# VectorE's work reordered, the expert up projection produced already turned, and eleven TensorE products whose results are not read

### What is the reference?

```python
# x, ctx: (32, 64, 128); S = 64, 16 heads of 8, 8 experts, 2 per token
x = x + spectral_attention(layernorm(x), ctx)   # FFTs over S, quaternion products of q, k, v, inverse FFT
x = x + ffn0(layernorm(x))
x = x + attention1(layernorm(x), ctx, ctx, mask)
x = x + ffn1(layernorm(x))

# ffn0 (8 experts, hidden 128, and a shared one)
shared = silu(x @ sh_up_w + sh_up_b) @ sh_down_w + sh_down_b
scores = softmax(xf @ gate_w.T); topk_w, topk_i = top_k(scores, 2); topk_w /= sum(topk_w) + 1e-20
h = silu(einsum('nd,edh->neh', xf, up_w) + up_b)
ye = einsum('neh,ehd->ned', h, down_w) + down_b
y = einsum('ned,ne->nd', ye, comb) + shared

# attention1
scores = einsum('bhqd,bhkd->bhqk', Q, K) * DK ** (-0.5)
attn = softmax(where(mask == 0, -inf, scores))
out = einsum('bhqk,bhkd->bhqd', attn, V) @ Wo.T + bo

# ffn1 (8 experts, hidden 512)
h = gelu(einsum('nc,ech->enh', xf, w1), approximate=False)
y = einsum('enh,ehc->enc', h, w2)
out = einsum('ne,enc->nc', comb, y)
```

### What was edited?

Three parts. First, VectorE's order in the spectral stage and in ffn0: norms two groups ahead stand around the query and key product; the second norm of groups 0 and 1 comes after both products; the softmax of the router is split in a first part (largest logit and differences) and the rest, and the second half's is done at units 10 and 13 in place of unit 17. TensorE's turns, logits and keys and ScalarE's copies move to match, and the logits go to another PSUM bank. Second, in ffn1 the weights w1 are now the stationary side: four products of 128 columns write the hidden values already turned, Gelu writes them to SBUF, and the four transposes with VectorE's copy of 512 columns are gone. VectorE copies the expert's w1 (128 x 512) into a ring of four buffers instead. Third, eleven products whose results nobody reads: two of 512 columns in each of attention steps 0 and 1, and seven of 384 columns in step 8.

```diff
@@ -36,6 +36,8 @@
 ET = (TOP * TOK + NE * (P - 1)) // P
 SKIP = 2 * TOP * TOK
 NX = 8
+KEEP_AT, KEEP = 8, 7
+NW = 4
 ROUND = 1.5 * 2.0 ** 23
 LN_EPS = 1e-5
 TOP_EPS = 1e-20
@@ -45,7 +47,7 @@
 HG = NG // 2
 UNITS = NE0 * NG
 ORDER = (NE,) + tuple(range(NE))
-NORMS = [(0, 0), (0, 1), (0, 2), (1, 0), (0, 3), (1, 1), (1, 2), (1, 3), (2, 0), (2, 1), (2, 2), (2, 3),
+NORMS = [(0, 0), (0, 1), (0, 2), (0, 3), (1, 0), (1, 1), (1, 2), (1, 3), (2, 0), (2, 1), (2, 2), (2, 3),
          (3, 0), (3, 1), (3, 2), (3, 3)]
 
 
@@ -174,11 +176,11 @@
         def tiles_at(at, n, shape):
             return arena[:, at:at + n * shape].rearrange("p (u k) -> p u k", u=n)
 
-        eh = tiles_at(0, 2, HC1 * P)
-        ehT = tiles_at(2 * HC1 * P, 2, HC1 * P)
-        ex = tiles_at(4 * HC1 * P, NX, D)
-        exT = tiles_at(4 * HC1 * P + NX * D, 2, D)
-        ey = tiles_at(4 * HC1 * P + (NX + 2) * D, 4, D)
+        w1_now = tiles_at(0, NW, HC1 * P)
+        ehT = tiles_at(NW * HC1 * P, 2, HC1 * P)
+        ex = tiles_at((NW + 2) * HC1 * P, NX, D)
+        exT = tiles_at((NW + 2) * HC1 * P + NX * D, 2, D)
+        ey = tiles_at((NW + 2) * HC1 * P + (NX + 2) * D, 4, D)
         Y = shared[:, 0:NC * D].rearrange("p (c t d) -> p c t d", c=TOP, t=NT)
 
         lmax = sb("lmax", [P, NT])
...
@@ -549,9 +550,8 @@
                         last = copy(left[:, g % 2, c, :].rearrange("p (t d) -> p t d", d=QD),
                                     q_b[:, :].rearrange("p (t c d) -> p c t d", c=4, d=QD)[:, c])
                     last.then_inc(q_copied, 1)
-                if j == 12:
-                    copy_turned(0, 0)
-            copy_turned(0, 1)
+                if j in (13, 14):
+                    copy_turned(0, j - 13)
 
             def copy_shares(g):
                 act.wait_ge(combT_ready, g + 1)
@@ -587,16 +587,17 @@
                 nc.scalar.activation(hid[:, i % 2, :], up_b[i % 2][:, :], ACT.Silu, bias=upb0_s[:, e:e + 1]).then_inc(hid_ready, 1)
                 if rank_no in (2, 4) and g % HG == rank_no // 2 - 1:
                     copy_shares(g)
-                if i == 8:
+                if i == 4:
                     copy_turned(0, 2)
-                if i in (10, 11, 14, 15):
-                    copy_whole((10, 11, 14, 15).index(i), side_b)
-                if i == 12:
+                if i in (8, 10, 12, 14):
+                    copy_whole((i - 8) // 2, side_b)
+                if i == 7:
                     copy_turned(0, 3)
+                if i == 11:
+                    exp_logits(1, NT // 2, NT)
                 if i == 17:
                     act.wait_ge(crow_ready, 1)
                     copy(crow[:, :], side_b[:, 0:D]).then_inc(crow_copied, 1)
-                    exp_logits(1, NT // 2, NT)
                 if i in (22, 24):
                     copy_turned(1, (i - 22) // 2)
                 if i in (23, 25):
@@ -656,8 +657,8 @@
                     copy_exT(i + 1)
                 act.wait_ge(eh_up, i + 1)
                 if i >= 2:
-                    act.wait_ge(ehT_ready, i - 1)
-                nc.scalar.activation(eh[:, i % 2], eup_b[i % 2][:, :], ACT.Gelu).then_inc(eh_ready, 1)
+                    act.wait_ge(ey_down, i - 1)
+                nc.scalar.activation(ehT[:, i % 2], eup_b[i % 2][:, :], ACT.Gelu).then_inc(eh_ready, 1)
             for g in range(NG):
                 act.wait_ge(Y_loaded[g], 16 * TOP)
                 for t in range(g * GT, (g + 1) * GT):
@@ -776,22 +777,33 @@
 
             norm_stats(0, 1)
             norm_apply(0, 1)
-            query_key_product(0)
-            value_product(0)
-            for g in range(1, NG - 1):
-                norm_stats(0, g + 1)
-                norm_apply(0, g + 1)
+            for g in range(2):
+                norm_stats(0, g + 2)
                 query_key_product(g)
+                norm_apply(0, g + 2)
                 value_product(g)
-                add_attention(g - 1)
-                dve.wait_ge(att_added, g)
-                norm_stats(1, g - 1)
-                norm_apply(1, g - 1)
-
-            def route(k, f, eps, lo, hi):
+            add_attention(0)
+            dve.wait_ge(att_added, 1)
+            norm_stats(1, 0)
+            add_attention(1)
+            dve.wait_ge(att_added, 2)
+            norm_stats(1, 1)
+            norm_apply(1, 0)
+            norm_apply(1, 1)
+            query_key_product(2)
+            value_product(2)
+
+            def logit_differences(k, f, lo, hi):
+                lg = logit_b[f][:, lo * NE:hi * NE].rearrange("p (t e) -> p t e", e=NE)
+                dve.wait_ge(logits_ready[f], k + 1 if f == 0 else 1)
+                step(nc.vector.tensor_reduce(lmax[:, lo:hi], lg, AX.X, ALU.max))
+                settle()
+                nc.vector.tensor_tensor(ldif[:, lo:hi, :], lg, lmax[:, lo:hi].unsqueeze(2).to_broadcast([P, hi - lo, NE]),
+                                        ALU.subtract).then_inc(ldif_ready, 1)
+
+            def route(k, eps, lo, hi):
 
                 n = hi - lo
-                lg = logit_b[f][:, lo * NE:hi * NE].rearrange("p (t e) -> p t e", e=NE)
 
                 def wide(v):
                     return v.unsqueeze(2).to_broadcast([P, n, NE])
@@ -799,12 +811,8 @@
                 def flat(v):
                     return v[:, lo:hi, :].rearrange("p t e -> p (t e)")
 
-                dve.wait_ge(logits_ready[f], k + 1 if f == 0 else 1)
                 if k == 0:
                     dve.wait_ge(pool_consts, 8)
-                step(nc.vector.tensor_reduce(lmax[:, lo:hi], lg, AX.X, ALU.max))
-                settle()
-                nc.vector.tensor_tensor(ldif[:, lo:hi, :], lg, wide(lmax[:, lo:hi]), ALU.subtract).then_inc(ldif_ready, 1)
                 dve.wait_ge(lexp_ready, k + 1)
                 step(nc.vector.tensor_reduce(lsum[:, lo:hi], lexp[:, lo:hi, :], AX.X, ALU.add))
                 settle()
@@ -860,9 +868,13 @@
             nc.vector.tensor_scalar(mbias[:, :, :], mask_s[:, :].unsqueeze(1).to_broadcast([S, 8, S]), 0.0, MASKED,
                                     ALU.is_equal, ALU.mult)
             nc.vector.tensor_copy(iddup[:, :, :], id_s[0:S, 0:S].unsqueeze(1).to_broadcast([S, 2, S])).then_inc(mbias_ready, 1)
+            logit_differences(0, 0, 0, NT // 2)
+            route(0, TOP_EPS, 0, NT // 2)
             add_attention(NG - 2)
-            route(0, 0, TOP_EPS, 0, NT // 2)
+            dve.wait_ge(att_added, NG - 1)
+            norm_stats(1, NG - 2)
             query_key_product(NG - 1)
+            norm_apply(1, NG - 2)
             for i in range(UNITS):
                 add_expert(i)
                 rank_no, e, g = unit_of(i)
@@ -870,22 +882,19 @@
                     add_bias(i, g)
                 if i == 1:
                     value_product(NG - 1)
-                if i == 3:
-                    dve.wait_ge(att_added, NG - 1)
-                    norm_stats(1, NG - 2)
                 if i == 4:
-                    norm_apply(1, NG - 2)
-                if i == 6:
                     add_attention(NG - 1)
-                if i == 7:
                     dve.wait_ge(att_added, NG)
                     norm_stats(1, NG - 1)
-                if i == 8:
+                if i == 5:
                     norm_apply(1, NG - 1)
+                if i == 10:
+                    logit_differences(1, 0, NT // 2, NT)
+                if i == 13:
+                    route(1, TOP_EPS, NT // 2, NT)
                 if i == 17:
                     dve.wait_ge(down_added, i)
                     norm_stats(2, 0)
-                    route(1, 0, TOP_EPS, NT // 2, NT)
                     norm_apply(2, 0)
                     dve.wait_ge(down_added, i + 1)
                     norm_stats(2, 1)
@@ -951,7 +960,8 @@
 
             for g in range(2, NG):
                 norm_apply(3, g)
-            route(2, 1, 0.0, 0, NT)
+            logit_differences(2, 1, 0, NT)
+            route(2, 0.0, 0, NT)
 
 
             def row(v, n):
@@ -1025,18 +1035,24 @@
             settle()
             nc.vector.nop().then_inc(index_ready, 1)
 
-            for i in range(ET + 1):
-                if i < ET:
-                    dve.wait_ge(ehT_ready, i + 1)
-                    if i >= 2:
-                        dve.wait_ge(ey_down, i - 1)
-                    nc.vector.tensor_copy(ehT[:, i % 2], eht_b[i % 2][:, :]).then_inc(ehT_copied, 1)
-                if i >= 1:
-                    j = i - 1
-                    dve.wait_ge(ey_down, j + 1)
-                    if j >= 4:
-                        dve.wait_ge(ey_stored[j % 4], 16 * (j // 4))
-                    nc.vector.tensor_copy(ey[:, j % 4], ey_b[j % 2][:, 0:D]).then_inc(ey_ready, 1)
+            def take_weights(i):
+                expert = dve.value_load(expert_i[0:1, i:i + 1], min_val=0, max_val=NE - 1)
+                if i >= NW:
+                    dve.wait_ge(eh_up, i - NW + 1)
+                nc.vector.tensor_copy(w1_now[:, i % NW], w1_s[:, expert, :, :].rearrange("p k h -> p (k h)")).then_inc(
```

(85 more changed lines are left out.)

### Where does the old version spend its time?

One profiled execution on the slowest core, in us unless ns is written; L12 is line 12 of the kernel. 1 busy time (PEld: TensorE's weight loads), 2 busy tenths in 40 slices (PEclk: granted clock), 3 DMA queues, 4 the chain that ended last, 5 costly groups with the idle time before them and its releaser, 6 DMA issues.

```text
span 480.1 us, 7796 instructions
## 1 busy us (share of the span) xinstructions
PE 387.8 (81%) x2601; PEld 263.9 (55%) x2601; DVE 251.5 (52%) x795; ACT 175.3 (37%) x341; POOL 139.6 (29%) x157
## 2 busy tenths in 40 slices
PE   2997769879996999677999999974149999999900
PEld 2654446557774677344555656654027777766700
DVE  3464828795648445733545454585933444334423
ACT  7332222422553444336444444520013333333222
POOL 6101110000552120252000000040146777777622
PEclk9999979797998999767555555565558999999955
DMA  7800000000037063003957000020001111211262
GB/s 227 288 1 1 0 0 2 1 1 0 14 86 164 1 129 71 1 2 86 363 109 126 0 2 1 2 65 23 1 22 44 50 48 49 52 47 46 42 176 86
DMA packets 19051, 29.19 MB, mean 61 GB/s; under 512 B 4218, under 2 KB 14569, under 8 KB 17860
## 3 DMA queue, kind: packets, MB, share of 16 engines
q1 hardware_dynamic: 16516, 24.02, 18.8%
q0 software_dynamic: 2496, 4.66, 3.7%
HBM read 21.33 MB, written 7.80 MB: 61 GB/s over the span
## 4 chain that ended last, share of the span: by engine, by line
PE 44%; DVE 8%; DMA 4%; issue 4%; POOL 4%; ACT 1%; SPq 1%; POOLq 0%; DVEq 0%; ACTq 0%
PE bank L1051 30%; PE bank L1260 6%; DMA arena<-normed,from_i 3%; PE bank L1278 2%; PE bank L1358 2%; POOL expert_out L503 2%; POOL arena L489 1%; PE bank L1150 1%; DMA shared<-expert_out 1%; DVE shared L1011 1%; PE bank L1345 1%; PE bank L1284 1%; DVE stats L686 1%; DVE shared L1009 1%; DVE X L848 1%
## 5 line engine op out<-in xcount | busy, mean ns | idle before, releaser
L1051 PE MATMUL bank<-w_s,arena 128*128 x390 | 82.4, 346 | 0.0
L462 POOL TENSOR_SCALAR veps<-mv 128x4 f32<-128x4 f32 x16 | 3.6, 228 | 233.7 <-DVE mv L689 233.4
L848 DVE SCALAR_TENSOR_TENSOR X<-bank,comb,X 128x128 f32<-128x128 f32 x144 | 40.1, 343 | 35.8 <-PE bank L1051 35.6
L515 ACT ACTIVATE arena<-bank 128x128 f32<-128x128 f32 (+1 forms) x71 | 23.1, 352 | 98.1 <-PE bank L1345 62.4
L1033 DVE COPY arena<-bank 128x512 f32<-128x512 f32 x39 | 27.0, 692 | 57.1 <-PE bank L1358 57.0
L1051 PEld LDWEIGHTS bank<-down_s,w_s 128*128 128x128 f32 x288 | 40.0, 203 | 29.1 <-issue 16.2
L1051 PEld LDWEIGHTS bank<-w_s,arena 128*128 128x128 f32 x390 | 50.1, 193 | 1.3 <-issue 0.5
L1051 PE MATMUL bank<-down_s,w_s 128*128 128x128 f32 x288 | 40.9, 288 | 8.3 <-ACT w_s L587 4.9
L515 ACT ACTIVATE Ct<-bank 128x128 f32<-128x128 f32 (+1 forms) x80 | 31.8, 406 | 35.0 <-PE bank L1260 25.7
L503 POOL DMA_INDIRECT expert_out<-arena,to_i x39 | 39.3, 1007 | 16.1 <-issue 8.9
L489 POOL DMA_INDIRECT arena<-normed,from_i x39 | 38.0, 974 | 19.8 <-issue 10.4
(11 more groups left out here) (177 smaller groups left out, 618.1 us busy)
## 6 DMA issues: line engine op xcount, KB each, us to landing
w_s<-in_w SPq DMA_DIRECT2D x2, 2048.0 KB, 11.1
shared<-expert_out SPq DMA_DIRECT2D x8, 256.0 KB, 4.8
stack<-w_s SPq DMA_DIRECT2D x8, 192.0 KB, 2.8
shared<-stack SPq DMA_DIRECT2D x8, 192.0 KB
stack<-arena SPq DMA_DIRECT2D x8, 192.0 KB, 2.9
arena<-stack SPq DMA_DIRECT2D x8, 192.0 KB
X<-in_x_t SPq DMA_DIRECT2D x4, 256.0 KB, 7.5
Ct<-in_c_t SPq DMA_DIRECT2D x4, 256.0 KB, 7.5
```

The costliest lines, as they stand in the source:

```text
L515: return nc.scalar.activation(dst, src, ACT.Copy)
L848: last = nc.vector.scalar_tensor_tensor(X[:, tile, :], down_b[i % 2][:, t * D:(t + 1) * D], comb[:, tile, e:e + 1], X[:, tile, :], ALU.mul ...
L1051: return nc.tensor.matmul(dst, lhsT, rhs, start=start, stop=stop, **kw)
```

### What were the times without the change?

| | |
|---|---|
| Time, median of 3 runs | 482.14 us (478.4 to 482.37) |
| The profiled execution | 481.96 us |
| Its span in the profile | 480.1 us |
| Mean granted TensorE clock | 0.796 |
| Busy share PE, PEld, DVE, ACT, POOL | 81%, 55%, 52%, 37%, 29% |

### What was predicted before the run?

PE with waits was taken to set the pace up to 165 us, PE at 1.2 GHz in the attention steps, GpSimd's transfers in the expert stage; 482 - 8 - 23 + 3 = 454 us, range 444 to 481.

### Faster or slower?

Faster: a run takes 5.4% less time than it did.

| | before | changed kernel |
|---|---|---|
| Time, median | 481.21 us (478.4 to 482.37, 4 runs) | 455.09 us (454.58 to 456.43, 4 runs) |
| Ratio | | 0.9455, 95% interval 0.9413 to 0.9497 |
| Profiled execution, its span | 481.96, 480.1 us | 455.19, 453.4 us |
| Mean granted TensorE clock | 0.796 | 0.875 |

The account below looks back on a forecast made before the run.

Parts of the forecast that it names:

- 8 us from the new order: Up to about 165 us: VectorE's new order gains about half of PE's 14.8 us of waits, 8 us.
- 20 us net from the TensorE clock in the attention steps: Attention steps: 23 us gained if the clock holds 2.4 GHz, less 3 us for the products; two chances in three.
- nothing from the expert stage: Expert stage: GpSimd's two indirect transfers a tile, 2.9 us, set the pace, so no gain is counted.
- two terms of the clock: Attention steps: 23 us gained by faster steps, and 3 us lost to the added products.
- The mechanism: Attention steps 0, 1 and 8: eleven products fill PE's holes and may hold the clock at 2.4 GHz.
- The size of a step at full clock: Attention steps: 2.4 us with hand-overs instead of 3.3 us, 0.9 us over some 26 steps, 23 us.
- The cost of the products: Attention steps: eleven products cost at most about 6 us, partly in idle time, so 3 us is counted.
- The forecast for a clock that stays down: Attention steps: without the clock staying up, the time is near 475 us; staying up has two chances in three.
- nearly full: Up to about 165 us: VectorE is itself nearly full, so the rest of PE's waits reappears elsewhere.
- The slow side: Whole kernel: clock stays 1.2 GHz, products cost 12 us, weight copies 12 us, 498 us; slower by over 1% 0.09.
- The feared slow way: Expert stage: weight copies in SBUF beside GpSimd's transfers stretch each tile by 0.3 us, 12 us in all.

### Why was the prediction right, and which of its terms missed?

The forecast was 454 us (444 to 481): 8 us from the new order, 20 us net from the TensorE clock in the attention steps, nothing from the expert stage. The kernel went from 481.21 to 455.09 us, ratio 0.9455 (0.9413 to 0.9497). That the clock in the attention steps would carry the gain came true. That the time came out within about 1 us of the forecast is luck: the 8 us of the new order did not come, two terms of the clock were off in opposite directions, and a gain in the expert stage that was put at nothing filled a part of the gap.

**The main cause: seven products of 384 columns whose results nobody reads, in attention step 8, bring TensorE's clock from 1.2 to 2.4 GHz, where it stays for the remaining steps.** The kernel before with the eleven products and no other part of the change took 454.01 us, ratio 0.9441; the changed kernel without the seven took 477.86 us against 479.75 us for the kernel before. With the seven in step 20, the clock rose there instead, at about 284 us, and the time was 473.81 us. So the rise follows the products. In the changed kernel the seven run from 237.15 to 243.66 us; the granted clock is 0.50 from 238 to 240 us, 0.79 from 240 to 242 us and 1.00 from 242 to 244 us. The Trainium skill, TensorE: Matmul & The Clock Gate, "What's actually happening", says that the default state is throttled and that activity releases it. The rise inside the seven agrees. The kernel before does not bear it out if activity means the busy share of the profile: there PE was 80.00 us of 80 busy from 225 to 305 us and the clock stayed 0.50.

**The mechanism was forecast, but not where it starts.** The prediction had the eleven products fill holes of PE in steps 0, 1 and 8 and so hold the clock at full speed from the start. There was no hole in step 8: in the kernel before PE was busy without one from about 225 us, and the place of the seven comes later, at 237 us in the changed kernel. There they stood wholly on the path and raised a clock that was down. The four in steps 0 and 1 held it at 1.00 from 200 to 205 us, where it was 0.50 before (200 to 202 us), and it fell to 0.50 at about 210 us all the same, after PE had been busy 2.70 us of 5 and then 3.16 us of 5:

```profile
200.00:205.00 5.00, 2.70 (x23) 1.35 (x23) 4.79 (x15) 1.88 (x4) 3.23 (x3) 1.00 0.01 2
205.00:210.00 5.00, 3.16 (x49) 1.69 (x49) 1.38 (x2) 2.79 (x6) 3.67 (x2) 1.00 0.02 5
210.00:215.00 5.00, 3.83 (x35) 2.57 (x34) 1.59 (x4) 1.77 (x4) 1.81 (x3) 0.51 0.33 79
```

Without the four the changed kernel took 457.07 us, ratio 0.9507 (0.9449 to 0.9566), which can't be told from the 0.9455 with them. The traces leave room for up to 3 us in the first steps and don't settle it: in the kernels without the seven in step 8, steps 0 to 11 took 41.45 and 42.93 us with the four and 40.86, 44.12 and 44.14 us without. In the trace of the 40.86 us the clock was 1.00 for some 10 us of these steps with no product added.

**The size of a step at full clock was mis-sized.** I took 2.4 us a step, from a supposed limit by hand-overs between engines, so 0.9 us less than 3.3 us, over 26 steps. Measured: 3.44 us at half clock and 2.02 us at full clock, 1.42 us less, over 20 steps, 28.3 us. PE is the bound at either clock: busy 20.00 us of the 20 from 260 to 280 us, with 188 products before and 315 now. VectorE was busy 15.74 us there. There was no limit by hand-overs above PE's own work, though that work did not halve with the clock: half of 3.44 us would be 1.72 us. Too small a gain a step and too many steps cancelled in part: 23 us forecast against 28.3 us.

**The cost of the products was mis-sized the other way.** I took at most 6 us of PE and 3 us on the path. The row of 654 ns for a 512-column product counts two records for each product (x72 for 36 units), so one product costs about twice that. The seven took 6.51 us of PE and the four 3.86 us. The step that holds the seven took 9.29 us, 5.9 us more than 3.44 us; in the three other kernels with the seven it took 7.98 to 8.82 us. The four cost no step time: step 0 to step 1 took 4.13 us with them and without. Net, the attention steps 0 to 31 went from 109.66 to 87.85 us, 21.8 us less, where the forecast had 20 us: two errors of size that nearly cancel. The forecast for a clock that stays down, near 475 us, is 477 us by its own terms (482 - 8 + 3); with the four products alone, where it did stay down, the kernel took 477.86 us.

**The 8 us of the new order failed as a step.** Half of 14.8 us of PE's waits was to be gained. With the new order alone the kernel took 483.45 us against 480.14 us, ratio 1.005 (1.0026 to 1.0075): slower by 0.5%. PE's waits from 55 to 165 us, in the spectral stage and the first part of ffn0, were not gained but moved, and grew, from 15.6 to 21.8 us. VectorE was not nearly full there, as the prediction had it: in the kernel before it was busy 68.06 of the 105 us from 60 to 165 us. The changed kernel's trace suggests why its new order is no better. The softmax of the router's first half now stands ahead of an addition to X and of the last group's products, and VectorE has nothing else in its order while it waits for the logits and then for the exponential. Its waits from 60 to 110 us (total us, times, longest):

```profile
DVE X L856 <- PE bank L1067: 6.9, 2, 4.7
DVE lsum L817 <- ACT lexp L533: 5.3, 1, 5.3
DVE lmax L799 <- PE bank L1067: 5.0, 1, 5.0
```

In the kernel before the same two waits of the router were 1.8 us for the logits and 0.3 us for the exponential. In exchange a wait of 7.6 us for a copy of ScalarE is gone, so that VectorE's waits from 60 to 110 us sum to 17.7 us against 13.3 us. The work held back, the last group's products among it, then keeps VectorE full while PE stands still:

```profile
90.00:95.00 5.00, 0.08 (x1) 0.11 (x1) 4.89 (x15) 0.03 (x1) 0.15 (x1) 0.91 0.00 0
95.00:100.00 5.00, 1.97 (x8) 1.67 (x8) 4.93 (x12) 0.00 (x0) 0.00 (x0) 0.50 0.00 0
```

PE's work in that hole is 2.05 us of 10, and the clock falls to 0.50 in it. That this one placement is the cause of the 0.5% was read from the trace and not run by itself.

**The expert stage was put at nothing and is worth 2 to 3 us.** The new up projection alone took 477.13 us against 480.14 us, ratio 0.9952 (0.9924 to 0.9979). The reason given holds for the middle of the stage: GpSimd's two indirect transfers a tile set the pace, 1.01 and 0.97 us with about 0.3 us behind each, 2.6 us a tile in both kernels. The prediction read 2.9 us, as it spread the idle time at the ends over the tiles. What was missed is the ends. From the start of the first gather to that of the last scatter it was 104.0 us before and 101.2 us in the changed kernel. The first scatter began 11.1 us after the first gather instead of 12.6 us. Near the end GpSimd twice waited 1.2 to 1.3 us for VectorE's copy of a result before, and now issues the last scatters without such a wait.

The order's loss and the up projection's gain cancel: the products alone reached 0.9441 and the whole change 0.9455. The product of the three ratios measured alone, 1.005 x 0.9952 x 0.9441, is 0.9443.

**The slow side.** The feared slow way, weight copies within SBUF that stretch GpSimd's transfers, did not occur: with the copies the transfers took 1013 and 975 ns, or 1009 and 989 ns in the changed kernel, and without them 1007 and 974 ns. The Trainium skill, GPSIMD Engine Reference, "Key points", says that GpSimd shares its SBUF interfaces with VectorE and that VectorE's 2-port mode contends with it. With the copies the mean of a transfer was 15 ns longer at most. The 39 copies themselves took 427 to 720 ns each, 522 ns on average; whether GpSimd is what stretches them, and whether they run in that mode, wasn't tried.

### What carries over to other kernels?

When TensorE is busy without a hole and the granted clock is 0.50, compare the same group at both clocks, and try one short dense stretch of wide products: here 6.5 us of them turned 3.44 us a step into 2.02 us for 20 steps. Put it early, but behind the engine's last holes: the four products at the start held the clock only to about 210 us, and in step 20 the seven left 12 more steps slow. Time each part of a bundle alone, as two of the three parts here cancelled. Moving an operation forward in an engine's program order moves its waits forward too, and what stands behind it can pay for them.

### What was not expected of the hardware?

A busy share of 100% didn't raise the clock. In the kernel before, PE was busy without a hole from about 225 to 305 us, mostly with small products (16 of 64 columns, 8 of 128 columns in bf16 with 96 rows), at a granted clock of 0.50 all along. The stretch in its trace:

```profile
225.00:305.00 80.00, 80.00 (x732) 46.91 (x726) 39.43 (x105) 38.28 (x83) 0.00 (x0) 0.50 0.38 98
```

The same mix, once the clock had been raised by the seven wide products, held 1.00 for 40 us, with PE again busy without a hole. So the dense part of this stage kept the level that it had, high or low. In the steps ahead of it the clock moved without any added product: in the kernel before it was 1.00 from about 212 to 222 us, and fell where PE was nearly idle:

```profile
220.00:222.00 2.00, 0.16 (x9) 0.12 (x12) 0.00 (x0) 1.92 (x5) 0.58 (x1) 1.00 0.00 0
224.00:226.00 2.00, 2.00 (x23) 0.82 (x21) 0.68 (x3) 0.90 (x3) 0.49 (x1) 0.50 0.10 23
```

Which of width, type or array use of the products makes the difference wasn't tried. The profile models where a product ends, so a PE that it shows busy all the time need not be at its peak.

The stages ahead of the attention steps also vary between executions. With the new order, step 0 began at 197.09, 195.03, 197.35, 198.59 and 198.96 us in five traces, with the old one at 198.16, 196.05 and 193.75 us. The 1.1 us by which it came earlier in the pair of traces can therefore not be put down to the change.
